# Causal self-attention of a two-layer perceiver: maxima subtracted on GpSimd, exponentials 512 columns wide on ScalarE, row sums on VectorE

## The diff under test

In the causal layer alone: GpSimd adds the negated maxima to the masked scores, four instructions of 256 elements a tile, and writes them straight into the block of `probs` that the turns read; ScalarE exponentiates each half of a tile in place with one instruction of 512 elements, without bias and without an accumulated sum; VectorE sums 1024 elements into the 16 row sums at the head of the next tile's round; and ScalarE copies the second turned bank as well as the first. The unmasked layer keeps its way.

```diff
--- before.py
+++ after.py
@@ -675,6 +675,13 @@
 
 
 QK, YO, TURN0, TURN1 = range(4)
+
+
+def own_probs(m, odd, h):
+
+    return m.probs[:, odd, :, 0:P].rearrange("p (g j) w -> p g j w", g=DC)[:, :, 2 * h:2 * h + 2, :]
+
+
 SELF = ["yT_in_psum", "yT_ready", "qk_in_psum", "q_ready", "qbd_ready", "k_ready", "v_in_psum", "v_ready",
         "scores_in_psum", "max_ready", "exp_done", "recip_ready", "scale_ready", "pT_in_psum", "pT_first_ready",
         "pT_second_ready", "context_in_psum", "context_ready", "out_in_psum", "bias_added", "context_chain"]
@@ -841,6 +848,13 @@
         last.then_inc(s.k_ready, 1)
 
     def exps(t, odd):
+        if L.causal:
+            for h in range(2):
+                act.wait_ge(s.moved, t * 2 + h + 1)
+                own = own_probs(m, odd, h)
+                last = nc.scalar.activation(own, own, ACT.Exp)
+            last.then_inc(s.exp_done, 1)
+            return
         for k in range(2 * NP):
             j, part = k // 4, k % 4
             g, c = part // BT, part % BT
@@ -848,16 +862,18 @@
                 act.wait_ge(s.max_ready, (n + t) * 2 + k // 8 + 1)
             p = g * PG + j
             at = j * 512 + part * S
-            source = m.shifted[:, odd, k, :] if L.causal else m.scores[:, at:at + S]
-            last = nc.scalar.activation(m.probs[:, odd, p, c * S:(c + 1) * S], source, ACT.Exp,
+            last = nc.scalar.activation(m.probs[:, odd, p, c * S:(c + 1) * S], m.scores[:, at:at + S], ACT.Exp,
                                         bias=m.neg_tile_max[:, odd, k:k + 1],
                                         accum_out=m.tile_sum[:, odd, c * NP + p:c * NP + p + 1])
         last.then_inc(s.exp_done, 1)
 
     def first_turns(t):
-        act.wait_ge(s.pT_in_psum, 2 * (n + t) + 1)
-        nc.scalar.activation(m.pT[:, 0:2, :, 0, :], m.bank[TURN0][:, :].rearrange("p (r j q) -> p r j q", r=2, j=2),
-                             ACT.Identity).then_inc(s.pT_first_ready, 1)
+        for g, (bank, ready) in enumerate(((TURN0, s.pT_first_ready), (TURN1, s.pT_second_ready))):
+            if g == 0 or L.causal:
+                act.wait_ge(s.pT_in_psum, 2 * (n + t) + g + 1)
+                nc.scalar.activation(m.pT[:, 2 * g:2 * g + 2, :, 0, :],
+                                     m.bank[bank][:, :].rearrange("p (r j q) -> p r j q", r=2, j=2),
+                                     ACT.Identity).then_inc(ready, 1)
 
     def tile(t, odd, stage=None):
         if stage != "last":
@@ -911,9 +927,16 @@
 
     def reciprocal(t, odd):
         dve.wait_ge(s.exp_done, n + t + 1)
+        if L.causal:
+            nc.vector.tensor_reduce(m.tile_sum[:, odd, :].rearrange("p (c n) -> p n c", c=BT),
+                                    m.probs[:, odd, :, 0:P].rearrange("p n (c k) -> p n c k", c=BT), AX_X,
+                                    ALU.add).then_inc(s.summed, 1)
+            dve.wait_ge(s.summed, t + 1)
         nc.vector.reciprocal(m.tile_inv[:, :], m.tile_sum[:, odd, :]).then_inc(s.recip_ready, 1)
 
     def second_turns(t):
+        if L.causal:
+            return
         dve.wait_ge(s.pT_in_psum, 2 * (n + t) + 2)
         nc.vector.tensor_copy(m.pT[:, 2:4, :, 0, :],
                               m.bank[TURN1][:, :].rearrange("p (r j q) -> p r j q", r=2, j=2))             .then_inc(s.pT_second_ready, 1)
@@ -1026,9 +1049,24 @@
                                 bc(m.tile_inv[:, :, None], [P, BT * NP, 2 * HD]),
                                 bc(m.own_half[:, None, :], [P, BT * NP, 2 * HD]), ALU.mult).then_inc(s.scale_ready, 1)
 
+    def less_max(t, odd):
+
+        pool.wait_ge(s.pT_in_psum, 2 * (n + t - 1))
+        for j in range(PG):
+            if j % 2 == 0:
+                pool.wait_ge(s.max_ready, (n + t) * 2 + j // 2 + 1)
+            kept = m.shifted[:, odd, 4 * j:4 * j + 4, :].rearrange("p (g c) k -> p g c k", g=DC)
+            most = m.neg_tile_max[:, odd, 4 * j:4 * j + 4].rearrange("p (g c) -> p g c", g=DC)
+            last = nc.gpsimd.tensor_tensor(m.probs[:, odd, j:j + PG + 1:PG, 0:P].rearrange("p g (c k) -> p g c k", c=BT),
+                                           kept, bc(most[:, :, :, None], [P, DC, BT, S]), ALU.add)
+            if j % 2 == 1:
+                last.then_inc(s.moved, 1)
+
     def tile(t, odd, stage=None):
         if stage != 0:
             scale(t - 1)
+        if L.causal:
+            less_max(t, odd)
         if stage != "last":
             spread(t + 1, 1 - odd)
         if stage not in ("last but one", "last"):
@@ -1908,7 +1946,7 @@
         c1, m1 = Named(**cross_sems, **by_name("c1", MASKED)), sems("m1", MIX1)
 
         s0 = Named(**self_sems, **by_name("s0", ["x_done", "z_chain"]))
-        s1 = Named(**self_sems, **by_name("s1", ["x_done", "kept"]))
+        s1 = Named(**self_sems, **by_name("s1", ["x_done", "kept", "moved", "summed"]))
         m.logits_ready = router.logits_ready
 
 
```

## The program it belongs to

```python
q = split_heads(x @ Wq + bq)
k = split_heads(x @ Wk + bk)
v = split_heads(x @ Wv + bv)
scores = jnp.einsum('bhqd,bhkd->bhqk', q, k) / math.sqrt(hd)
causal = jnp.tril(jnp.ones((s, s), dtype=bool))
scores = jnp.where(causal[None, None], scores, jnp.asarray(-10000.0, scores.dtype))
probs = jax.nn.softmax(scores, axis=-1)
ctx = jnp.einsum('bhqk,bhkd->bhqd', probs, v)
ctx = ctx.transpose(0, 2, 1, 3).reshape(b, s, d)
return ctx @ Wo + bo
```

## The kernel as it stood

| what | value |
|---|---|
| time, median of 3 (lowest to highest) | 1238.31 us (1237.68 to 1241.76) |
| the profiled execution: its own time, its span | 1236.71 us, 1234.9 us |
| busy share of the span: PE, DVE, ACT, POOL | 88%, 64%, 57%, 35% |
| mean granted clock of TensorE | 0.925 of full speed |
| causal self stage | about 892 to 1030 us |
| ScalarE there: 256 exponentials of 64 columns, mean of one | 334 ns, and 187 ns for each read of the accumulated sum |
| unmasked self stage of the first layer | about 326 to 448 us |

### Profiler output for the unedited kernel

The page is one execution under the profiler, slowest core; times in us unless marked ns, Lnnn a source line. Parts: engine busy times, 40 slices in busy tenths (PEclk is TensorE's granted clock), DMA queues, the critical chain, the costliest instruction groups (busy, mean ns, idle before and its releaser), DMA issues.

```text
span 1234.9 us, 41450 instructions
## 1 busy us (share of the span) xinstructions
PE 1089.3 (88%) x15438; PEld 933.1 (76%) x15438; DVE 785.6 (64%) x2677; ACT 701.4 (57%) x2794; POOL 437.7 (35%) x554
## 2 busy tenths in 40 slices
PE   6999999998599974998899999999789988169996
PEld 4888888886588863897688888888587877148885
DVE  5777767675266656464789898887457774764211
ACT  4666766674499851232567676767389983012231
POOL 2122222210666620543555555553223330012332
PEclk9999999999799985899799999999889996569998
DMA  5441010101000010443222222234000004014551
GB/s 190 155 185 45 25 34 25 34 17 37 1 3 2 2 49 22 115 132 106 73 83 64 85 68 83 62 85 163 2 2 3 0 2 137 3 27 159 170 175 18
DMA packets 49732, 81.67 MB, mean 66 GB/s; under 512 B 7504, under 2 KB 39408, under 8 KB 46704
## 3 DMA queue, kind: packets, MB, share of 16 engines
q1 hardware_dynamic: 43168, 66.94, 16.2%
q0 software_dynamic: 6480, 13.57, 5.0%
HBM read 66.86 MB, written 13.63 MB: 65 GB/s over the span
## 4 chain that ended last, share of the span: by engine, by line
PE 75%; DVE 10%; ACT 6%; issue 5%; POOL 2%; DMA 1%; DVEq 0%; POOLq 0%; ACTq 0%
PE aux L215 9%; PE scores L251 9%; PE aux L224 9%; PE scores L237 6%; PE aux L265 5%; PE aux L1658 5%; PE scores L1669 4%; ACT sb_probs L852 4%; PE aux L1254 3%; PE aux L206 3%; PE scores L1264 3%; PE aux L698 3%; PE aux L279 2%; PE aux L756 2%; DVE sb_shifted L905 2%
## 5 line engine op out<-in xcount | busy, mean ns | idle before, releaser
L372 ACT ACTIVATE sb_probs<-scores,sb_neg_max 128x256 f32<-128x256 f32 x256 | 117.8, 489 | 94.2 <-DVE sb_neg_max L454 94.2
L372 ACT ACTIVATE sb_probs<-sb_probs,sb_neg_max 128x256 f32<-128x256 f32 x256 | 126.9, 504 | 55.5 <-DVE sb_neg_max L469 55.5
L224 PE MATMUL aux<-sb_proj,sb_ctx_slots 128*128 128x256 f32 x512 | 132.1, 381 | 0.5 <-DVE sb_V L474 0.5
L215 PE MATMUL aux<-sb_ctx_slots,sb_proj 128*128 128x256 f32 x512 | 127.7, 393 | 0.0
L251 PE MATMUL scores<-sb_shapes,sb_probs 128*128 128x128 f32 x1024 | 124.4, 273 | 2.4 <-ACT sb_probs L372 2.4
L251 PEld LDWEIGHTS scores<-sb_shapes,sb_probs 128*128 128x128 f32 x1024 | 115.3, 140 | 11.6 <-ACT sb_probs L372 5.2
L595 POOL TENSOR_TENSOR sb_inv_rows<-sb_inv_sum,sb_shapes 128x256 f32<-128x256 f32 x64 | 39.4, 616 | 204.7 <-DVE sb_inv_sum L494 204.7
L215 PEld LDWEIGHTS aux<-sb_ctx_slots,sb_proj 128*128 128x128 f32 x512 | 94.5, 194 | 21.7 <-issue 10.9
L224 PEld LDWEIGHTS aux<-sb_proj,sb_ctx_slots 128*128 128x128 f32 x512 | 90.6, 191 | 9.8 <-DVE sb_V L474 1.1
L463 DVE CUSTOM_DVE_ANT_0 sb_probs<-scores,sb_add_mask 128x256 f32<-128x256 f32 x256 | 93.7, 419 | 5.3 <-issue 5.3
L454 DVE TENSOR_REDUCE sb_neg_max<-scores 128x2 f32<-128x512 f32 x128 | 79.5, 684 | 21.0 <-PE scores L237 21.0
(11 more groups left out here) (235 smaller groups left out, 2555.0 us busy)
## 6 DMA issues: line engine op xcount, KB each, us to landing
sb_ctx_slots<-in_ctxT SPq DMA_DIRECT2D x64, 256.0 KB, 3.4
sb_w<-in_mix_w SPq DMA_DIRECT2D x16, 1024.0 KB, 7.0
sb_keep_drop<-mask_rows SPq DMA_DIRECT2D x32, 256.0 KB, 3.6
o_rows<-sb_pT SPq DMA_DIRECT2D x39, 128.0 KB, 2.3
sb_w<-in_mix_w SPq DMA_DIRECT2D x2, 2048.0 KB, 8.5
sb_proj<-in_proj SPq DMA_DIRECT2D x3, 1024.0 KB, 5.1
y_rows<-sb_y SPq DMA_DIRECT2D x16, 128.0 KB, 1.7
y_rows<-sb_z SPq DMA_DIRECT2D x16, 128.0 KB, 1.7
```

The lines of the kernel that those rows point to most:

```text
L215: last = nc.tensor.matmul(m.ring[0][:, g * S2:(g + 1) * S2], L.wk[:, d, g * P:(g + 1) * P], m.ctxT[:, slot, d, :], start=d == 0, stop=d == ...
L224: last = nc.tensor.matmul(m.ring[1][:, k * D:(k + 1) * D], m.ctxT[:, slot, d, k * P:(k + 1) * P], L.wv[:, d, :], start=d == 0, stop=d == D ...
L372: last = nc.scalar.activation(m.probs[:, c, p, :], source, ACT.Exp, bias=m.neg_max[:, c, 2 * j + g:2 * j + g + 1], accum_out=m.row_sum[:, ...
```

## Forecast, written ahead of the run

The causal stage's cycle through VectorE's copy set 8.21 us a tile; 7.6 was expected, VectorE and TensorE limiting. 0.6 us times 15 tiles is 9, less about 1 at the end: 1238.3 - 8 = 1230 us, range 1224 to 1240.

## Timing with the edit

Faster: a run takes 1.3% less time than it did.

| | before | changed |
|---|---|---|
| median (lowest to highest), first comparison | 1237.99 us (1234.5 to 1241.76) | 1220.85 us (1220.17 to 1227.06) |
| ratio, 95% interval | | 0.9872 (0.9829 to 0.9916) |
| median, second comparison | 1236.33 us (1231.27 to 1239.18) | 1220.89 us (1219.9 to 1223.97) |
| ratio, 95% interval | | 0.9899 (0.9867 to 0.9932) |
| span of the profiled execution | 1234.9 us | 1218.2 us |

The changed kernel is faster, by 1.0 to 1.3%.

What follows compares the result with a forecast made beforehand.

Steps and rivals of the forecast that it cites:

- the cycle in which TensorE waits for this copy behind both maxima: Causal stage: scores, masked copies and maxima, copy, scaling and product, next projections set the 8.21 us tile; TensorE waits 0.68 us.
- The sum of 1024 elements: New VectorE work in each causal tile, put at about 1.22 us from the costs of 512 and 256 columns.
- the additions: Four GpSimd additions of 256 columns a causal tile, about 0.61 to 0.73 us each, 2.7 in all, before the spread.
- VectorE's work: Causal stage: VectorE's 6.09 us of work a tile become 6.6, about 7.5 with gaps and the wait for the sum.
- The feared way to a slower kernel: Strided GpSimd additions cost 1.05 us each, making 8.5 us a causal tile and 1243 us; slower had chance 0.12.
- The steady tile: Causal stage: 7.6 us a tile expected instead of 8.21, VectorE and TensorE limiting together.
- TensorE's own limit: 7.3 us a tile, from the unmasked stage's 1430 matmuls in 65.0 us against 1284 in 65.5.
- 0.6 us for every tile: Causal stage: gain of 0.6 us a tile times 15 tiles, 9 us.
- subtracted 1 us: End of the causal stage: about 1 us of the gain lost, as the last sum stands in the open.

## Review

### Why the prediction was right in its direction and cause, and wrong in its size

**The main cause.** Most of the gain comes from moving the copy of the second turned bank from VectorE to ScalarE: this alone gave 10.9 of the 15.4 us by the medians. Before, TensorE waited for that copy in 15 of 16 tiles, 12.2 us in all, because it stood behind the masked copies and maxima of the next tile in VectorE's order. With this copy moved and nothing else, a tile fell from 8.21 to 7.54 us and the kernel from 1236.33 to 1225.46 us, ratio 0.9927 (0.9905 to 0.995). With everything else of the change and the copy left on VectorE, a tile took 8.84 us and the kernel 1240.13 us, slower than before. The forecast had named as the limit the cycle in which TensorE waits for this copy behind both maxima, and that step held.

**The price of the new work: right but for VectorE's total.** The sum of 1024 elements was put at 1.22 us and took 1.21; the additions at 0.61 to 0.73 us took 0.612. VectorE's work was put at 6.6 us a tile and measured 7.0 (62.68 us in nine tiles). Most of the rest is one step of the layer norm on 128x2 elements, whose record took 160 ns before and up to 757 ns in the changed kernel; why is not shown. The feared way to a slower kernel, 1.05 us for each addition, did not come.

**The steady tile: nearly right, with the wrong engine.** The forecast said 7.6 us, with VectorE and TensorE limiting together, and 7.3 us as TensorE's own limit. The 12 tiles of the middle took 89.72 us instead of 96.99, 0.61 us less each, and the forecast had 0.6. In most of them the period is 7.46 to 7.6 us, with TensorE busy 65.09 us of 65.5 and VectorE 61.28. TensorE alone sets the pace: its usual period in the unmasked layer's stage, where the same matmuls run with hardly a gap, is 355.32 - 347.86 = 7.46 us too (kernel before):

```profile
347.86 1.12 PE L724 MATMUL scores<-sb_K,sb_qbd 32*128 32x64 f32 x32
355.32 1.12 PE L724 MATMUL scores<-sb_K,sb_qbd 32*128 32x64 f32 x32
```

The 7.3 came from the ratio of matmul counts in two windows. Counts are a poor ruler where some records are missing: the distance between the same instruction in two tiles is the better one, and TensorE's busy time before comes near it too, 59.80 / 65.5 x 8.21 = 7.50 us.

**The beginning: missed.** The forecast took 0.6 us for every tile. But in the second tile the wait for the copy was 1.53 us, and TensorE's granted clock fell to half behind it:

```profile
903.93 0.65 PE L746 MATMUL aux<-sb_shapes,sb_inv_rows 128*32 128x64 f32 x32 [1.53 <-DVE sb_pT L918]
905.39 3.48 PE L698 MATMUL aux<-sb_yT,sb_proj 128*128 128x128 f32 x16
```

These are two rows of the timeline of the kernel before. Its window of 906 to 908 us has the clock at 0.50 of 2.4 GHz, the 1.2 GHz level (third number from the end):

```profile
906.00:908.00 2.00, 2.00 (x11) 2.00 (x11) 0.96 (x3) 1.26 (x8) 0.37 (x1) 0.50 0.00 0
```

The changed kernel does the same sixteen matmuls with no wait at the full level:

```profile
900.45 2.05 PE L705 MATMUL aux<-sb_yT,sb_proj 128*128 128x128 f32 x16
```

That one tile went from 9.64 to 6.64 us. Of the 3.0 us, 1.53 are the wait and 3.48 - 2.05 = 1.43 the clock. With the copy alone moved that tile took 6.65 us, and with everything but the copy 9.69, so this too belongs to the copy. The Trainium skill, in "TensorE: Matmul & The Clock Gate", section "HAM oscillation — how this bites in real kernels", tells of waits that let the clock fall, so that the next work starts slow; the rows agree in that the slow matmuls stand behind the wait. That the wait caused the fall was not tried by itself, and a wait does not decide it alone: in a second execution of the changed kernel TensorE waited 2.04 us in the first tile and did the same sixteen matmuls at the full level, in 2.05 us.

**The end: wrong sign, and the largest single miss.** The forecast subtracted 1 us, since the last sum stands in the open. It does: TensorE waits 1.39 us there for the reciprocals that GpSimd spreads. But the forecast did not count what stands in the open beside it before the change: sixteen small exponentials of about 5.4 us, for which TensorE waited 1.95 us ahead of the last turns, which then took 1.94 us against 1.09 in the changed kernel (first fence before, second changed, both timelines):

```profile
1023.28 1.94 PE L733 MATMUL aux<-sb_shapes,sb_probs 128*128 128x128 f32 x8 [1.95 <-ACT sb_probs L852]
```

```profile
1007.52 1.09 PE L740 MATMUL aux<-sb_shapes,sb_probs 128*128 128x128 f32 x8 [0.98 <-DVE sb_contextT L957]
...
1010.87 0.65 PE L753 MATMUL aux<-sb_shapes,sb_inv_rows 128*32 128x64 f32 x32 [1.39 <-POOL sb_inv_rows L1048]
```

From the last scores to the next stage it takes 11.88 us instead of 14.82: 2.94 us gained instead of 1 lost, 3.9 us of the miss. TensorE's waits ahead of the last two tiles' turns and scaling fell from 0.90 + 1.70 + 1.95 to 0.98 + 1.39 us, 2.2 less. The rest, about 0.8 us, is mainly the clock: both kernels ran some matmuls there at the half level, the kernel before more of them. Neither half of the change does this alone: with the copy alone moved the stretch was 15.84 us, with everything but the copy 14.76, where TensorE waited 3.35 us for that copy on VectorE. With the whole change it was 11.88 and 11.83 in two executions, and with the exponentials of the last two tiles put back to the old manner 17.18.

**Ahead of the stage: not the change's.** Of the 16.7 us between the two profiled executions, 3.35 us lie before the first scores of the stage. The program is the same there, and the same changed kernel had that landmark at 887.03 and at 889.81 us; across the five traced executions with all or part of the change it ranged over 7.6 us. What the change gives is therefore read from the stage, 13.3 us (15.1 in the second execution), and the two measured ratios, 0.9872 (0.9829 to 0.9916) and 0.9899 (0.9867 to 0.9932), are of the same size (15.8 and 12.5 us).

So the two traces have 7.3 us for the middle, 3.1 for the first three tiles and 2.9 for the end, where the forecast had 9 for all tiles less 1 at the end. The step that failed is the end, put at 1 us lost; the early tiles, put at 0.6 us each, come second with 1.3 us.

**What the two halves are worth.** The wide exponentials bring no more than 0.1 us in a steady tile, since TensorE's 7.46 us lie just below the 7.54 us that a tile takes when ScalarE has the small exponentials and both copies and is busy all the time. First to last scores takes 112.70 us with the copy alone and 113.42 and 111.68 in two executions with all of the change, while the end is 4.0 us shorter. The medians differ by 1225.46 - 1220.89 = 4.6 us. So the new exponentials are worth something at the end of the stage and only beside the moved copy; without it they made the kernel 3.8 us slower by the medians.

### What to carry to other kernels

Look for the small piece of work that an engine does late in its round while the busiest engine waits for it: moving 0.68 us of copy to an engine that does it at the right point of its own order was worth more than the rest of the change, which took three quarters of the exponentials' time off a nearly full engine. Price the first tiles and the last separately from the middle: there, latency is in the open, and matmuls at half the clock can stand behind a wait. Read a period from the distance of equal instructions, not from counts, and the share of a change from landmarks around its stage, not from the end of the program.

### What the runs showed of the hardware

ScalarE had more room than its busy time told. Before, its records covered 59.81 of 65.5 us, 7.5 us a tile by the window; with one more 512-column copy of about 0.6 us the tile took 7.54 us. The starts show where the room was. Before, in the tile from 950.47 us, ScalarE waited 0.23 us and 0.27 us for TensorE, the copy of a turned bank started 0.44 us after the `yT` copy, and the first exponential 0.72 us after that. With the second copy added and nothing else changed, both waits were gone, the same distances were 0.26 and 0.97 us, and so the second copy added 0.25 us there. Records overlap when instructions wait in line: two such copies took 1.08 us in the changed kernel, where one is 0.597, and the next instruction started 0.26 us after the start of the `yT` copy of 0.42 us. The Trainium skill, in "ScalarE: Activation LUTs", section "What ACT_TABLE_LOAD costs", has back-to-back instructions overlap by about 93 ns; the two copies come near it, with 2 x 0.597 - 1.08 = 0.11 us, and behind the `yT` copy the trace shows more, 0.16 us. ScalarE's busy time was thus more than it needed here, and whether it can take more is better read from the starts of consecutive instructions.

GpSimd's place in the order showed once: the last scores of the changed kernel waited 1.20 us, with the spread that they need running from 999.16 to 1000.34 us on GpSimd behind the subtraction. The last period was 6.53 us there, and 5.27 with the copy alone moved, where no subtraction stands ahead of the spread.

```profile
999.16 1.18 POOL L1041 TENSOR_TENSOR sb_qbd<-sb_q,sb_shapes 128x256 f32<-128x256 f32 x2
...
1000.45 1.21 PE L731 MATMUL scores<-sb_K,sb_qbd 32*128 32x64 f32 x32 [1.20 <-issue]
```
